# A two-layer graph network on one core: prologue, first step and tail rebuilt

## What was changed

First norm: for graphs 0 and 1 it runs in two halves of two tiles each on VectorE, GpSimd and ScalarE, and TensorE's transposes of the first half wait for that half alone. Graph 1's norm is placed among the other work of the prologue and of step -1, and that of graph 2 moves to the start of step 0 on VectorE and behind attention's scaling on GpSimd.

TensorE: `keep_busy` puts transposes of the identity matrix, whose result nobody reads, into places where TensorE waits: 15 before the weights land, 5 after the turn of W, 8 before the first product and 36 after the turn of graph 0's scores.

Graph 0's scores: s2 has a bank of its own (ps_C), its turn waits for the copied scores and not for the low half of h, and the two score banks swap places. ScalarE's and VectorE's work on the first two transposed tiles of attention moves up among the exponents.

G (the product of Wq and Wk) is made after graph 0's y, in the bank that held WvT; its loads go behind the one of the adjacency matrix. In step 0 the transposes of graph 1's h0 go behind the first y tile, and all four h tiles of graph 1 go ahead of the transposes of g.

Tail: the squares of tiles 1 to 3 of the last graph are written to PSUM and not to SBUF, and each of the last four output tiles waits for its own product and not for a pair.

```diff
+def first_norm(b):
+    before = 2 * min(b.index, 2) + max(b.index - 2, 0)
+    tiles = [(0, 1), (2, 3)] if b.index < 2 else [(0, 1, 2, 3)]
+    return [(part, before, before + 1 + i) for i, part in enumerate(tiles)]
...
-        s2_ps = ps_B[:, 0, :]
+        s2_ps, first_s2_ps = ps_B[:, 0, :], ps_C[:, 0, :]
         z_ps = [ps_B[:, 1, :], ps_D[:, 0, :]]
+        first_z_ps = z_ps[::-1]
...
-        WvT_ps, G_ps = (bank.rearrange("p (t c) -> p t c", t=CT) for bank in (ps_D[:, 1, :], ps_C[:, 1, :]))
+        WvT_ps = G_ps = ps_D[:, 1, :].rearrange("p (t c) -> p t c", t=CT)
+        idle_ps = ps_C[:, 1, 0:P]
...
+            sp.dma_start(adj_sb[:], tiled(adj)).then_inc(adj_in, DMA)
             sp.dma_start(Wq_in, tiled(Wq)).then_inc(Wqk_landed, DMA)
             sp.dma_start(Wk_in, tiled(Wk)).then_inc(Wqk_landed, DMA)
-            sp.dma_start(adj_sb[:], tiled(adj)).then_inc(adj_in, DMA)
...
             def moments0(b):
-                moments(mom0, small0, rstd0, bias0, slice(0, NT), mom0_done, var0_done, rstd0_done, bias0_done,
-                        h0_done, b)
+                for part, before, now in first_norm(b):
+                    moments(mom0, small0, rstd0, bias0, slice(part[0], part[-1] + 1), mom0_done, var0_done, rstd0_done,
+                            bias0_done, h0_done, before, now)
...
-                if coming:
+                if coming and cur:
...
+                    if nxt.index == 0:
+                        moments0(coming)
...
-            def normalise0(b):
+            def normalise0(b, parts=(0, 1)):
                 wait(act, h0_turned[CT - 1], b.before)
-                act.wait_ge(bias0_done, b.now)
-                for t in range(NT):
-                    ins = act.activation(h0[:, t, :], x_sb[b.slot][:, t, :], ACT.Relu, bias=bias0[:, t:t + 1],
-                                         scale=rstd0[:, t:t + 1])
-                ins.then_inc(h0_done, 1)
+                for part, _, now in first_norm(b)[parts[0]:parts[-1] + 1]:
+                    act.wait_ge(bias0_done, now)
+                    for t in part:
+                        ins = act.activation(h0[:, t, :], x_sb[b.slot][:, t, :], ACT.Relu, bias=bias0[:, t:t + 1],
+                                             scale=rstd0[:, t:t + 1])
+                    ins.then_inc(h0_done, 1)
...
+                if t == 1 and b.index == 0:
+                    act.wait_ge(h_lo_done[1], b.now)
                 if t == 1:
 
                     wait(act, out_added[0], b.before - 1)
                 if t > 1:
                     act.wait_ge(e_done[t - 2], b.now)
-                act.activation(z_ps[t % 2], s2_ps, ACT.Prelu, bias=s_sb[:, t, 0:1],
-                               alpha=LEAK).then_inc(z_done[t], 1)
+                act.activation((z_ps if b.index else first_z_ps)[t % 2], s2_ps if b.index else first_s2_ps, ACT.Prelu,
+                               bias=s_sb[:, t, 0:1], alpha=LEAK).then_inc(z_done[t], 1)
...
-                act.activation(squares[:, t, :], rel[:, t, :], ACT.Square).then_inc(squared[t], 1)
+                act.activation(rel_ps[t] if b.final and t else squares[:, t, :], rel[:, t, :],
+                               ACT.Square).then_inc(squared[t], 1)
...
+                if cur and cur.index > 0:
                     upper_attT(0, cur)
                     upper_attT(1, cur)
...
+                    if cur.index == 0:
+                        upper_G()
                     normalise1(0, cur)
-                if later:
+                if later and cur:
                     normalise0(later)
                 if cur:
                     normalise1(1, cur)
+                if later and not cur:
+                    normalise0(later, (0,))
                 if nxt:
                     upper_h(0, nxt)
+                if later and not cur:
+                    normalise0(later, (1,))
...
+                        upper_attT(0, nxt)
                     exponent(2, nxt)
+                    if nxt.index == 0:
+                        upper_attT(1, nxt)
                     exponent(3, nxt)
-                    if nxt.index == 0:
-                        upper_G()
...
-            def statistics0(b):
-                wait(dve, mom0_done, b.before)
+            def statistics0(b, parts=(0, 1)):
                 dve.wait_ge(x_in[b.slot], b.x_landed)
-                statistics(x_sb[b.slot], bn0, mom0, range(NT), bn0_done, mom0_done, rstd0_done, b)
+                for part, before, now in first_norm(b)[parts[0]:parts[-1] + 1]:
+                    wait(dve, mom0_done, before)
+                    statistics(x_sb[b.slot], bn0, mom0, part, bn0_done, mom0_done, rstd0_done, before, now)
...
-                dve.tensor_tensor(sum_sq[:], squares[:, 0, :] if t == 1 else sum_sq[:], squares[:, t, :],
+                dve.tensor_tensor(sum_sq[:], rel_ps[t], squares[:, 0, :] if t == 1 else sum_sq[:],
                                   ALU.add).then_inc(sum_sq_done[t - 1], 1)
...
+                    if b.final and t % 2:
+                        dve.wait_ge(out_done[half], b.now + 1)
...
+                if cur and cur.index == 0:
+                    statistics0(later)
+                if cur and cur.index > 0:
                     lower_attT(0, cur)
                     lower_attT(1, cur)
                 if nxt:
                     lower_h0T(nxt)
                     if nxt.index == 0:
+                        statistics0(Graph(1), (1,))
                         lower_WvT()
...
+            statistics0(Graph(1), (0,))
             dve.wait_ge(Wa_made, 1)
             dve.tensor_copy(W_ext_hi[:, :, C:C + 2], Wa_ps).then_inc(Wa_hi_done, 1)
             dve.wait_ge(Wa_hi_done, 1)
             dve.tensor_tensor(W_ext_lo[:, :, C:C + 2], Wa_ps, W_ext_hi[:, :, C:C + 2].bitcast(F32),
                               ALU.subtract).then_inc(W_ext_done, 1)
-            statistics0(Graph(1))
...
+            def keep_busy(n):
+                for _ in range(n):
+                    pe.transpose(idle_ps, ident[:], ident[:])
             pe.wait_ge(consts_made, 3)
+            keep_busy(15)
             pe.wait_ge(W_a_in, 3 * DMA)
             pe.transpose(ps_C[:, 0, 0:2 * CT], a_rows[0:2 * CT, :], ident[0:2 * CT, 0:2 * CT])
             pe.matmul(ps_C[:, 0, 2 * CT:2 * CT + 1], ones[0:1, :], beta_row[0:1, :], start=True, stop=True)
             turn_weight(ps_A[:, 0, :], W_in).then_inc(turned, 1)
+            keep_busy(5)
...
+                pe.wait_ge(WvT_done, 1)
                 for c in range(CT):
                     for t in range(CT):
-                        mm = pe.matmul(ps_C[:, 1, c * C:(c + 1) * C], Wq_in[:, t, cols(c)], Wk_in[:, t, :],
+                        mm = pe.matmul(ps_D[:, 1, c * C:(c + 1) * C], Wq_in[:, t, cols(c)], Wk_in[:, t, :],
...
-                wait(pe, e_done[2], b.before)
-                pe.wait_ge(h0_done, b.now)
+                wait(pe, e_done[3 if b.index == 1 else 2], b.before)
                 for c in range(CT):
                     for t in range(NT):
+                        for part, _, now in first_norm(b):
+                            if c == 0 and t == part[0]:
+                                pe.wait_ge(h0_done, now)
                         tr = pe.transpose(ps_B[:, c, cols(t)], h0[:, t, cols(c)], ident[:])
...
-                if b.index == 0 and t == 2:
-                    pe.wait_ge(G_done, 1)
+                if b.index == 0 and t == 0:
+                    pe.wait_ge(z_done[NT - 1], 1)
...
-                        if m == NT - 1 and n % 2:
+                        if m == NT - 1:
...
+                if b.index == 0:
+                    pe.wait_ge(G_done, 1)
...
             def turn_s2(b):
+                if b.index == 0:
+                    pe.wait_ge(beta_copied, 1)
                 for p in range(2):
-                    pe.wait_ge(h_lo_done[p], b.now)
+                    pe.wait_ge((h_lo_done if b.index else s_copied)[p], b.now)
                 for t in range(NT):
-                    tr = pe.transpose(s2_ps[:, cols(t)], s_sb[:, t, 1:2].to_broadcast([P, P]), ident[:])
+                    tr = pe.transpose((s2_ps if b.index else first_s2_ps)[:, cols(t)], s_sb[:, t, 1:2].to_broadcast([P, P]), ident[:])
...
+                first = cur and cur.index == 0
+                if nxt and not first:
                     turn_h0(nxt)
                 if cur:
                     y_tile(0, cur)
+                    if first:
+                        turn_h0(nxt)
                     turn_att(2, cur)
                     turn_att(3, cur)
                     y_tile(1, cur)
                     y_tile(2, cur)
                     y_tile(3, cur)
+                    if first:
+                        make_G()
                 if last and not last.final:
                     out_product((0, 1), last)
                     turn_sum_sq(last, cur)
                 if nxt:
                     if nxt.index == 0:
                         make_WvT()
+                        keep_busy(8)
```

(56 more changed lines are left out.)

## The computation

```python
def layer0(x, W, a, beta, mask):           # graph attention
    h = x @ W
    s1, s2 = h @ a[:256, 0], h @ a[256:, 0]
    e = leaky_relu(s1[:, :, None] + s2[:, None, :], 0.2) * mask
    return elu(softmax(e, axis=2) @ h + beta * h)

def layer1(g, adj, Wq, Wk, Wv):
    q, k, v = g @ Wq.T, g @ Wk.T, g @ Wv.T
    rel = adj.T * (q @ k.T)
    return (rel / norm(rel, axis=2, keepdims=True)) @ v

h = relu(layernorm(x));  x = x + layer0(h, W, a, beta, adj)
h = relu(layernorm(x));  x = x + layer1(h, adj, Wq, Wk, Wv)
```

## Where the time went without the edit

| | |
|---|---|
| median of 3 runs | 517.03 us |
| the profiled execution's own time | 518.65 us |
| its span in the trace | 516.9 us |
| TensorE (PE) busy | 495.5 us, 96% of the span |
| VectorE (DVE) busy | 393.9 us, 76% |
| ScalarE (ACT) busy | 355.6 us, 69% |
| GpSimd (POOL) busy | 311.4 us, 60% |
| mean granted clock of TensorE | 0.986 |
| chain that ended last | 92% PE |

### Profiler output for the unedited kernel

How to read it: one execution, slowest core, us unless ns; L and a number is a source line. 1 busy time by engine, 2 the same in 40 slices (tenths; PEclk the granted TensorE clock), 3 DMA queues, 4 the chain that set the end, 5 groups by cost and what they waited for, 6 DMA issues and landing times.

```text
span 516.9 us, 10263 instructions
## 1 busy us (share of the span) xinstructions
PE 495.5 (96%) x3547; PEld 463.7 (90%) x3547; DVE 393.9 (76%) x989; ACT 355.6 (69%) x707; POOL 311.4 (60%) x469
## 2 busy tenths in 40 slices
PE   4697999999999999999999999999999999999996
PEld 4586998999999899999989899998989999998985
DVE  4665888878788787878888777887878786877755
ACT  3645967677685867769586777958676785957642
POOL 2333683938477493847748394865839385573924
PEclk9977999999999999999999999999999999999999
DMA  8101002020201102020110202020020101001011
GB/s 292 34 1 41 2 21 63 3 81 2 83 0 39 46 2 82 1 82 1 47 37 2 82 2 82 0 62 23 1 82 2 42 2 42 1 1 42 2 42 42
DMA packets 18590, 19.54 MB, mean 38 GB/s; under 512 B 614, under 2 KB 18026, under 8 KB 18538
## 3 DMA queue, kind: packets, MB, share of 16 engines
q1 hardware_dynamic: 18538, 18.88, 11.6%
HBM read 10.49 MB, written 8.39 MB: 37 GB/s over the span
## 4 chain that ended last, share of the span: by engine, by line
PE 92%; DVE 2%; ACT 2%; POOL 1%; issue 1%; DMA 1%; DVEq 0%; ACTq 0%; POOLq 0%
PE ps_C L738 9%; PE ps_C L734 9%; PE ps_C L739 9%; PE ps_D L739 8%; PE ps_D L738 8%; PE ps_D L734 8%; PE ps_A L752 5%; PE ps_A L734 4%; PE ps_A L738 4%; PE ps_A L739 4%; PE ps_B L761 3%; PE ps_A L837 3%; PE ps_A L838 3%; PE ps_A L843 3%; PE ps_C L827 3%; PE ps_B L734 2%
## 5 line engine op out<-in xcount | busy, mean ns | idle before, releaser
L265 POOL TENSOR_SCALAR att<-att,row_inv 128x512 f32<-128x512 f32 x64 | 44.5, 695 | 131.8 <-DVE row_inv L529 131.7
L273 POOL TENSOR_TENSOR rel_lo<-rel,rel_hi 128x512 fp32r<-128x512 f32 x64 | 81.5, 1306 | 7.7 <-ACT rel_hi L393 7.5
L337 ACT ACTIVATE g<-x1p,bias,rstd 128x256 f32<-128x256 f32 x64 | 34.8, 591 | 45.0 <-POOL bias L253 45.0
L738 PE MATMUL ps_C<-h_lo,attT_hi 128*128 128x256 f32 x256 | 64.9, 285 | 0.0
L739 PE MATMUL ps_C<-h_hi,attT_lo 128*128 128x256 f32 x256 | 64.6, 283 | 0.0
L739 PE MATMUL ps_D<-v_hi,rel_lo 128*128 128x256 f32 x240 | 60.1, 283 | 0.0
L738 PE MATMUL ps_D<-v_lo,rel_hi 128*128 128x256 f32 x240 | 60.1, 283 | 0.0
L365 ACT ACTIVATE att<-e,minus_max 128x512 f32<-128x512 f32 x64 | 46.4, 724 | 16.7 <-DVE minus_max L523 16.7
L533 DVE TENSOR_TENSOR attT_lo<-ps_A,attT_hi 128x512 fp32r<-128x512 f32 x64 | 42.7, 689 | 14.7 <-ACT attT_hi L370 14.7
L738 PEld LDWEIGHTS ps_C<-h_lo,attT_hi 128*128 128x128 f32 x256 | 48.7, 190 | 0.1
L739 PEld LDWEIGHTS ps_C<-h_hi,attT_lo 128*128 128x128 f32 x256 | 48.8, 191 | 0.0
(11 more groups left out here) (138 smaller groups left out, 1532.4 us busy)
## 6 DMA issues: line engine op xcount, KB each, us to landing
x_sb<-in_x SPq DMA_DIRECT2D x16, 512.0 KB, 4.7
out<-y_out SPq DMA_DIRECT2D x15, 512.0 KB, 3.2
adj_sb<-in_adj SPq DMA_DIRECT2D x1, 1024.0 KB, 7.9
out<-y_out SPq DMA_DIRECT2D x2, 256.0 KB, 2.2
w_stage<-in_L_gnn_W SPq DMA_DIRECT2D x1, 256.0 KB
w_stage<-in_L_gnn_Wv SPq DMA_DIRECT2D x1, 256.0 KB, 4.9
w_stage<-in_L_gnn_Wq SPq DMA_DIRECT2D x1, 256.0 KB, 5.1
w_stage<-in_L_gnn_Wk SPq DMA_DIRECT2D x1, 256.0 KB, 5.3
```

The source lines that it names most:

```text
L265: pool.tensor_scalar(att[:, t, :], att[:, t, :], row_inv[:, t:t + 1], 1.0, ALU.mult, ALU.mult).then_inc(scaled[t], 1)
L273: pool.tensor_tensor(rel_lo[:, t, :], rel[:, t, :], rel_hi[:, t, :].bitcast(F32), ALU.subtract).then_inc(rel_lo_done[t], 1)
L738: pe.matmul(dst, lhs[k][0], rhs[k][1], start=False, stop=False)
```

## A guess before measuring

TensorE was taken to bound the steady steps from 50 us, leaving gains only in the first 50 us and last 13. Gains of 5 + 3 + 1.9 + 1.3 = 11.2 us, less 0.7, gave 506.5 us, range 503.0 to 510.5.

## Measured

Faster: a run takes 1.2% less time than it did.

The changed kernel takes 510.43 us, the median of four runs (509.85 to 511.10); the kernel before takes 516.65 us beside it. The ratio is 0.9884, with an interval from 0.9857 to 0.9911: about 6.2 us faster, where 10.5 were forecast. The span of the profiled execution is 508.1 us and TensorE is busy for 498.1 us of it, 98%.

A forecast was written before the change was run, and what follows sets the result against it.

The forecast's parts named there:

- attention 5 us earlier: Before graph 0's scores: halved norm and faster transposes 2 us, faster product 1.7, earlier turn of the scores 1.4.
- up to 3 us back from a full clock: Step 0: idle transposes in the 2.5 us wait for attention undo the 0.50 clock of the next 6 us.
- 1.9 from tiles of the next product put ahead of a wait: Step 0: two tiles, 2.6 us at the slow pitch, move into the wait for g; 1.9 us net.
- 1.3 in the tail: Tail: faster sums of squares bring the last transpose 1.2 us earlier, outputs by tile add a little; 1.3 us.
- 0.7 for new waits: Whole kernel: 0.7 us taken off the summed gains for waits that meet anew.
- The halved norm and faster transposes: Before graph 0's first product: second half ready about 1.1 us earlier, eight transposes from 1.97 to about 1; together 2 us.
- The two terms behind that: Graph 0: product from 4.5 to 2.9 us, gain 1.7 if the clock is up; scores turned from their copy, 1.4.
- GpSimd's 1.3 us for each tile of attention: Step 0: condition on the gain of up to 3 us, as far as GpSimd's time per tile allows it.
- The wait for the upper half of g: Step 0: this wait shows once two product tiles move ahead of it, 0.7 us.
- G was to hide in the wait for g: Step 0: making G fits into the wait for g; no size of its own given.
- a slow stretch behind g may stay: Step 0: the wait for g stays and slow work behind it may stay as well; no size given.
- The way to the other side: Start: clock stays half, 36 fillers take 7.7 us, delay attention 3, wait for g adds another; 518.5 us; slower 0.03.

## Looking back

### Why the prediction was right in direction and too large

The forecast was 506.5 us, from 517.03: attention 5 us earlier, up to 3 us back from a full clock, 1.9 from tiles of the next product put ahead of a wait, 1.3 in the tail, less 0.7 for new waits. The changed kernel takes 510.43 us against 516.65 before, a gain of 6.2 where 10.5 were forecast.

**The main cause of the measured outcome is the moved work, not the idle transposes.** Without any of its idle transposes the changed kernel still takes 511.21 us against 516.90, so 5.7 us come from what was moved (3.2 to 8.2 by the interval). Its trace, beside a second profile of the kernel before whose span is 5.8 us longer, has attention 3.0 us earlier, 1.7 us less between g (attention's result after the second norm) and the product behind it, and 1.5 less in the tail; attention with y is no faster in it (0.3 us longer), and the product behind g is 0.3 shorter. The idle transposes put into the kernel before bring 1.2 us (515.67). Three of the moves alone, graph 0's scores in a bank of their own, two tiles of the next graph's product h ahead of the wait for g, and the new tail, bring 3.6 us (513.44 against 517.05); about 2 more are left, by subtraction and not clear of the noise, to the halved first norm and the rebuilt order.

**Attention 5 us earlier: 2.9 were measured, and the missing 2.2 lie ahead of graph 0's first product.** The halved norm and faster transposes were to bring that product forward by 2 us; it started at 14.00 us, 0.2 later than the 13.79 of before. (Against a second profile of the kernel before, where it started at 14.20, attention came 3.6 us earlier.)
- The second half of the norm was to be ready 1.1 us earlier, and came 0.37 earlier (9.90 against 10.27 us). GpSimd's chain of four small instructions costs nearly as much for two columns as for four (the power 0.70 against 1.03 us), and it now runs twice in a row: 5.58 to 7.11 and 7.19 to 8.78 us.
- The eight transposes ahead of the product were to shrink from 1.97 us to 1 and took 1.95: they still ran at the slow pitch, about 0.22 us each, twice what the 36 took later, in spite of 15 and 5 idle transposes ahead of them.
- Eight more idle transposes, at the slow pitch too, stood in front of the product, whose last operand was ready at 13.15 us. Without these eight it started at 13.00, of which 0.3 us come from weights that landed earlier: in these two executions the eight cost 0.7 us.

The two terms behind that were right. From the product's start to the copy of its last scores it is 3.26 us instead of 5.04, 1.8 saved for 1.7 forecast (its own figures, 4.5 less 2.9 us, give 1.6). That the idle transposes made this product fast is not shown, and luck may have a part in it: with three of the moves and no idle transpose it ran fast from its start as well, and with the idle transposes put into the kernel before its first 1.2 us ran slow. The transposes that turn the scores waited 0.34 us where they had waited 1.70, 1.36 saved for 1.4.

**Up to 3 us back from a full clock during attention and y: 1.6 came against the execution that the forecast was read from, and 0.2 against the second profile of the same kernel.** This step took the slow stretch as work of TensorE that halves when the clock doubles. It named one condition, GpSimd's 1.3 us for each tile of attention, and took nothing off for it. A mean clock of 0.73 over 11.7 us, in the first of these executions, means 6.3 us at half speed, hence 3.2 us to be had; at 1.00 the stretch takes 10.0 us, 1.7 less. In the second, 0.84 over 10.3 us leaves 1.6 to be had, and 0.3 came; without the idle transposes the change has 0.81 over 10.5 us, 2.0 to be had, and 0.5 came. About 1.4 us are missing each time.

Most of this is seen: faster matrix work meets waits that it used to cover. TensorE is idle for 0.95 us of the stretch in the change, for 0.21 to 0.24 in the three slower executions, mostly waiting for tiles of attention that GpSimd scales, 0.60 and 0.27 us. From start to start these waits weigh more. The four transposes of a tile take about 0.4 us, but those of the second tile started 1.25 us after those of the first, and those of the fourth 0.87 us after those of the third: 1.3 us more than the transposes need. Some 0.4 us of such waiting was there at the slow clock too, where the first eight took 2.16 us from start to start and eight without a wait take 1.75. So about 0.9 of the missing 1.4 us is new waiting, more than the 0.7 us that the forecast took off for the whole kernel; the rest is not accounted for.

The new order does not explain it. In the change GpSimd stands idle for 1.08 us ahead of the third tile; there the copies of the first two turned tiles stand among the exponents on ScalarE. That these copies cause the gap is read from the order on the engines and was not tried alone. But with the idle transposes alone in the kernel before, GpSimd has no such gap, and at a clock of 1.00 the stretch takes 9.9 us all the same, with TensorE idle for 0.81.

**The baseline was part of it.** The execution that the forecast was read from took 518.65 us; the median of 19 runs is 516.90. Of these 19, seven lie between 518.7 and 519.4 us, all with a mean clock of 0.986, which was that execution's too. A second profile of the same kernel shows attention with y at a clock of 0.84 in place of 0.73, the product behind g at 0.86 in place of 0.72, and a span 1.9 us shorter. A gain read out of slow stretches cannot exceed what the usual execution loses in them.

**Two tiles of the next graph's product h ahead of the wait for g: right.** The time from the transposes of g's second half to the product behind it goes from 3.50 us (3.06 in the second profile) to 1.33, that is 1.7 to 2.2 us for 1.9 forecast. The wait for the upper half of g shows as 0.67 us, for 0.7 forecast. G was to hide in the wait for g; from the end of y to the transposes of g's second half it is 0.28 us longer than before. That a slow stretch behind g may stay was right as a possibility. In the change and in the change without idle transposes that product ran at 1.00, 0.9 us shorter than in the first profile of before and 0.3 shorter than in the second, a gain that the sum did not have. Without the eight idle transposes ahead of the first product, and with three of the moves alone, it had waits of 1.29 and 0.67 us and of 2.23 and 0.67 ahead of it, ran at 0.62 and took 1.5 to 1.6 us longer than in the change.

**The tail: right.** The three sums of squares, 1.28, 1.18 and 1.50 us with both operands in SBUF, take 0.68 to 0.69 with one of them in PSUM. From the last graph's first masked relation to the last output it is 11.18 us instead of 12.68: 1.5 for 1.3 forecast.

**The way to the other side did not come about.** The 36 idle transposes were feared at 7.7 us; they took 4.09, at a clock of 1.00, and attention's transposes waited 0.33 us behind them. The 518.5 us given for that way is not the sum of its terms: 3 us and one more on 517.03 make 521, and which gains were taken off again is not said.

What stays open: each of these medians lies in a spread of 1.3 to 4 us, so whether the idle transposes add anything to the moved work (510.43 with, 511.21 without) is not settled, nor what the eight ahead of the product cost over many executions (511.82 without them).

### What to carry to other kernels

Before a slow stretch is priced as work that halves, look for the waits that it covers: of the 1.6 to 3.2 us that a full clock could give back here, about 1.4 never came through, some 0.9 of it as new waiting. Profile the kernel before twice when part of the gain is to come from the clock, and read the sum from the execution nearest the median. Work that can go in front of a wait, an operand that lets a consumer start on the copy and not on its refinement, and an operand moved from SBUF to PSUM, away from the one that GpSimd was working in, gave their forecast sizes within 0.3 us each; splitting a chain of small instructions in two, and filling a wait right up to its end, did not.

### What the runs showed of the hardware

The same program shows its slow stretches at different lengths. In two executions of the kernel before, attention with y ran at a mean clock of 0.73 and 0.84, and 19 runs lie between 515.1 and 519.4 us. The first product ran at the fast pitch (0.12 us for 258 columns) from its start in the kernel with three of the moves, which has no idle transposes, and began at the slow one (0.21 us) in the change without its idle transposes and in both profiles of the kernel before, where it stayed there up to 17.8 and 19.1 us. The Trainium skill, "TensorE: Matmul & The Clock Gate", section "What's actually happening", says that the number of slow multiplications at a kernel's start differs from run to run. The traces agree.

The clock can fall inside dense work: in the change without the eight idle transposes ahead of the first product a multiplication of 512 columns took 0.41 us and a later one 0.63, with no wait between them; waits of 1.29 and 0.67 us lay ahead of the product that they belong to. With the same two waits the changed kernel kept 1.00.

With 36 idle transposes in the wait for attention the granted clock was 1.00 there and each took 0.11 us (36 in 4.09); without them it was 0.54. The Trainium skill, "TensorE: Matmul & The Clock Gate", section "Part 4: PE-mode transpose", says that the full clock does not engage for transposes. These transposes, in 32 bits, did run at the full clock, and the measurement decides. That transposes raise the clock no run shows: the first 15 idle ones, in a row from 1.51 us, took 3.46 us, about 0.23 each, and the eight ahead of the first product were still slow.

An addition on VectorE with two operands in SBUF took 1.50 us while GpSimd was subtracting in SBUF, and 0.69 with one operand in PSUM, while GpSimd was subtracting as before. The Trainium skill, "SBUF — State Buffer", section "Who interferes with whom", says that an instruction of VectorE with two SBUF inputs contends with one of GpSimd that reads SBUF, and that one with at most one SBUF input, outside the 2-port modes, does not. The two numbers agree.
